# A transformer layer on eight cores: dense passes beside attention issued as four matmuls of 32 output columns

## The diff under test

`dense_mm` takes the place of the single matmul in the six kinds of dense items. Inside `merge`, wherever there are attention items beside them, it splits each pass into four matmuls with 32 of the stationary tile's columns each, which write 32 partitions of the bank each; the moving operand is the same for all four. Without attention beside it a pass stays one matmul. The transposes are not touched. The order of items, which is planned when the program is built, is not changed.

```diff
+        groups = [1]
+
+        def dense_mm(b, lhs, rhs, cch):
+            w = 128 // groups[0]
+            for r in range(0, 128, w):
+                mi = nc.tensor.matmul(out=b[r:r + w], lhsT=lhs[:, r:r + w], rhs=rhs,
+                                      start=(cch == 0), stop=(cch == NCH - 1))
+            return mi
...
-                    mi = nc.tensor.matmul(
-                        out=banks[b], lhsT=xT[g][:, SPW * cch + 128 * u:SPW * cch + 128 * u + 128],
-                        rhs=wtile(wn)[:, 512 * cch:512 * cch + 512],
-                        start=(cch == 0), stop=(cch == NCH - 1))
+                    mi = dense_mm(banks[b], xT[g][:, SPW * cch + 128 * u:SPW * cch + 128 * u + 128],
+                                  wtile(wn)[:, 512 * cch:512 * cch + 512], cch)
...
         def merge(att, den, halves=False):
             part_done = []
+            groups[0] = 4 if att else 1
```

More of the change, by code:

```diff
@@ L345, in run @@
                         yield
-                    mi = nc.tensor.matmul(
-                        out=banks[b], lhsT=wtile(wn)[:, 512 * cch + 128 * (dch % 4):
-                                                         512 * cch + 128 * (dch % 4) + 128],
-                        rhs=xT[g][:, SPW * cch:SPW * cch + SPW],
-                        start=(cch == 0), stop=(cch == NCH - 1))
+                    mi = dense_mm(banks[b], wtile(wn)[:, 512 * cch + 128 * (dch % 4): 512 * cch + 128 * (dch % 4) + 128],
+                                  xT[g][:, SPW * cch:SPW * cch + SPW], cch)
                 t = PE.done(mi, HALF)
@@ L463, in run @@
                         yield
[L464 to L467, removed]
+                    mi = dense_mm(banks[b], QO[g % 2][:, SPW * cch + 128 * u:SPW * cch + 128 * u + 128],
+                                  wtile(wn)[:, 512 * cch:512 * cch + 512], cch)
                 t = PE.done(mi, HALF)
@@ L601, in run @@
                         yield
[L602 to L606, removed]
+                    mi = dense_mm(banks[b][:, 0:n], wtile(wn)[:, 512 * cch + 128 * (kch % 4): 512 * cch + 128 * (kch % 4) + 128],
+                                  xk[:, SPW * cch + v:SPW * cch + v + n], cch)
                 t = PE.done(mi, HALF * n / 512)
@@ L635, in run_r @@
                         yield
[L636 to L639, removed]
+                    mi = dense_mm(banks[b], xr[:, SPW * cch + 128 * u:SPW * cch + 128 * u + 128],
+                                  wtile(wr_n)[:, 512 * cch:512 * cch + 512], cch)
                 t = PE.done(mi, HALF)
@@ L659, in run_v @@
                         yield
[L660 to L663, removed]
+                    mi = dense_mm(banks[b], kact[:, SPW * cch + 128 * u:SPW * cch + 128 * u + 128],
+                                  wtile(wv_n)[:, 512 * cch:512 * cch + 512], cch)
                 t = PE.done(mi, HALF)
```

## The computation

```python
# x: [16, 2048, 1024] f32; 16 heads of 64; causal mask
def attn(x):
    q, k, v = (proj_heads(x, W) for W in (Wq, Wk, Wv))
    p = softmax(q @ k.T / 8 + causal_mask)
    return (p @ v).reshape(b, s, 1024) @ Wo.T
def ffn(x):
    xp = shift_by_one_token(x)               # zeros for the first token
    xr = mu_r * x + (1 - mu_r) * xp
    xk = mu_k * x + (1 - mu_k) * xp
    return sigmoid(xr @ Wr.T) * (square(relu(xk @ Wk.T)) @ Wv2.T)
x = layernorm(x + attn(x))
x = layernorm(x + ffn(x))
```

## Where the time went without the edit

| | before |
|---|---|
| median of 3 runs | 1374.29 us |
| lowest, highest | 1374.26, 1400.73 us |
| profiled execution: time, span of its slowest core | 1375.22, 1373.6 us |
| spans of the 8 cores | 1359.0 to 1373.6 us |
| PE busy | 1227.5 us (89%), 9,899 matmuls |
| PEld busy (overlaps PE) | 521.2 us (38%), 10,052 loads |
| ACT, DVE, POOL busy | 726.8, 650.5, 324.0 us |
| chain of waits | PE 78%, DVE 5%, issue 5%, ACT 4%, DMA 3% |
| DMA | 186.21 MB, 136 GB/s |

### One profiled run, no edit

One profiled execution on the slowest core, in us unless ns is written; L12 is line 12 of the kernel. 1 busy time (PEld: TensorE's weight loads), 2 busy tenths in 40 slices (PEclk: granted clock), 3 DMA queues, 4 the chain that ended last, 5 costly groups with the idle time before them and its releaser, 6 DMA issues.

```text
span 1373.6 us, 27595 instructions; the slowest of 8 cores (1359.0 to 1373.6 us)
## 1 busy us (share of the span) xinstructions
PE 1227.5 (89%) x9899; PEld 521.2 (38%) x10052; DVE 650.5 (47%) x1126; ACT 726.8 (53%) x1004; POOL 324.0 (24%) x440
## 2 busy tenths in 40 slices
PE   4999798989999598999996999999999979799776
PEld 1443243434433233333442444443343323333343
DVE  0015454546635164244176255636572525714696
ACT  1346454465655467666343244656565566867221
POOL 1001134211521104311125311631153110530141
PEclk9999899999999899999998999999999999999988
DMA  9977267963224712127742364434422372322302
GB/s 162 237 190 191 63 163 160 243 208 124 77 79 153 199 70 79 70 78 211 234 143 72 130 213 165 129 127 171 159 84 94 133 228 70 114 73 77 124 32 92
DMA packets 52548, 186.21 MB, mean 136 GB/s; under 512 B 11584, under 2 KB 27840, under 8 KB 36032
## 3 DMA queue, kind: packets, MB, share of 16 engines
q0 software_dynamic: 16416, 119.54, 30.7%
q1 hardware_dynamic: 36000, 64.89, 15.0%
HBM read 159.49 MB, written 31.46 MB: 139 GB/s over the span
## 4 chain that ended last, share of the span: by engine, by line
PE 78%; DVE 5%; issue 5%; ACT 4%; DMA 3%; SPq 3%; POOL 1%; DVEq 0%; ACTq 0%; POOLq 0%
PE DB L346 15%; PE S L712 9%; PE PVb L753 9%; PE DB L464 8%; PE DB L602 8%; PE DB L660 7%; PE DB L636 7%; PE DB L376 7%; PE DEN L776 4%; ACT P L727 4%; SPq L823 3%; DMA rb<-rec 2%; PE DB L503 2%; DVE rec L815 2%; DMA ring<-wq 1%
## 5 line engine op out<-in xcount | busy, mean ns | idle before, releaser
L727 ACT ACTIVATE P<-S 128x1024 bf16<-128x1024 f32 (+3 forms) x640 | 535.3, 899 | 170.5 <-PE S L712 170.1
L712 PE MATMUL S<-QO,Kt 64*128 64x512 bf16 (+3 forms) x1280 | 185.9, 352 | 35.1 <-ACT P L727 34.2
L346 PE MATMUL DB<-xT,ring 128*128 128x512 bf16 x737 | 173.4, 384 | 23.5 <-DMA ring<-wq 19.4
L753 PE MATMUL PVb<-P,Vt 128*32 128x512 bf16 (+3 forms) x2560 | 178.5, 356 | 9.2 <-DVE u_s L813 5.5
L737 DVE TENSOR_TENSOR P<-P,tri_s 128x512 bf16<-128x512 bf16 x128 | 63.6, 498 | 225.7 <-ACT P L727 225.6
L831 POOL TENSOR_TENSOR QO<-u_s,rb 128x512 bf16<-128x512 f32 x63 | 80.9, 1284 | 375.6 <-DMA rb<-rec 266.9
L262 POOL DMA_DIRECT2D ring<-wscr x90 | 52.7, 585 | 372.2 <-PE S L712 208.9
L464 PE MATMUL DB<-ring,QO 128*128 128x512 bf16 x456 | 111.6, 392 | 20.6 <-POOL QO L831 16.2
L776 PE MATMUL DEN<-P,ones 128*32 128x256 bf16 (+1 forms) x2244 | 120.3, 270 | 9.5 <-DVE rec L815 9.5
L602 PE MATMUL DB<-xk,ring 128*128 128x512 bf16 (+1 forms) x461 | 106.4, 382 | 10.3 <-DVE xk L524 7.9
L346 PEld LDWEIGHTS DB<-xT,ring 128*128 128x128 bf16 x768 | 71.3, 98 | 109.7 <-issue 33.2
(11 more groups left out here) (117 smaller groups left out, 1206.8 us busy)
## 6 DMA issues: line engine op xcount, KB each, us to landing
ring<-wscr POOLq DMA_DIRECT2D x90, 1024.0 KB, 5.8
rb<-rec SPq DMA_DIRECT2D x504, 32.0 KB, 2.4
x<-x SPq DMA_DIRECT2D x28, 512.0 KB, 7.3
wscr<-ring SPq DMA_DIRECT2D x14, 1024.0 KB, 10.1
y<-x SPq DMA_DIRECT2D x28, 512.0 KB, 7.0
xT<-xt POOLq DMA_DIRECT2D x6, 1024.0 KB, 10.9
ring<-wq POOLq DMA_DIRECT2D x2, 1024.0 KB, 24.4
kact<-xt POOLq DMA_DIRECT2D x2, 1024.0 KB, 17.9
```

The lines of the kernel that those rows point to most:

```text
L346: mi = nc.tensor.matmul(out=banks[b], lhsT=wtile(wn)[:, 512 * cch + 128 * (dch % 4): 512 * cch + 128 * (dch % 4) + 128], rhs=xT[g][:, SPW ...
L712: mi = nc.tensor.matmul(out=sp[:, 512 * hh:512 * hh + n], lhsT=Kt[r, T * t + 128 * j:T * t + 128 * j + 128], rhs=QO[g % 2][r, SPW * t + q0 ...
L727: tok[("exp", k)] = SE.done(nc.scalar.activation(out=p3[:, :, 0:n], in_=s3, func=AF.Exp, bias=EXP_BIAS, scale=0.125), 0.14 + 2 * n / 1145)
L753: nc.tensor.matmul(out=PVb[r:r + 32, q0:SPW], lhsT=Vt[:, D * j + 128 * t + r:D * j + 128 * t + r + 32], rhs=P[:, p0 + h0:p0 + h0 + SPW - q ...
```

## A guess before measuring

The prediction took TensorE to bound the kernel where the change acts. From 1374 us it took 20 us for the removed changes of form and added 9 us for the pace of split passes: about 1363 us, range 1335 to 1405.

## Timing with the edit

The kernel needs nearly the same time, 0.49% less.

| | before | after |
|---|---|---|
| median of 12 runs each, one chip | 1375.9 us | 1370.66 us |
| ratio after to before | | 0.9951, 95% interval 0.9936 to 0.9967 |
| profiled execution: time, span of its slowest core | 1375.22, 1373.6 us | 1365.98, 1364.4 us |
| spans of the 8 cores | 1359.0 to 1373.6 us | 1347.0 to 1364.4 us |
| instructions of the slowest core | 27,595 | 45,398 |

The kernel is about 7 us faster: 1 - 0.9951 is 0.5% of 1375.9 us. Some executions of either kernel had a lower granted clock on part of the cores and took longer; the medians take them in, the ratio leaves them out.

What follows compares the result with a forecast made beforehand.

Steps and rivals of the forecast that it cites:

- The boundary from the denominators to the dense item goes, 250 times 0.08 us, 20 us: Beside attention, denominators to dense item is no longer a change of form: some 250 times 0.08 us, 20 us less.
- A split pass is level with a whole one to 0.003 us, 9 us more: Dense passes beside attention: split and whole forms level to about 0.003 us on 2,944 passes, say 9 us more.
- A transpose keeps its form, so nothing is saved where one follows: In units where a transpose follows the denominators, no saving; hence some 250 boundaries saved out of 320 units.
- Four times the instructions, sustained, could slow each pass to 0.24 us, for 1413 us: Rival, whole dense items: split passes at 0.24 us, not 0.22, add 59 us, giving 1413; slower by over 2%: 0.26.
- The sum, 1363 us, 11 us down: Whole kernel: 1374 - 20 + 9, about 1363 us; within 2% was given 0.54.

## Afterwards

### Why the prediction was right, and where its sum was off

The main cause of the measured outcome is that TensorE loses about 0.1 us each time the form of its matmuls (rows by columns) changes. The change took that boundary out where a dense item follows the denominators: a round of S, PV, denominators and one dense item went from 3.134 to 3.028 us, and with two and three items it was the same 0.106 us. 167 rounds a core show it, 18.8 us in all; some 10 us of that were lost again elsewhere, by two costs that are told below and by waits. With the boundary moved behind the first pass of each item, the one-item round was back at 3.135 us and each further item of a row cost 0.22 us; that kernel took 1413.13 us against 1380.95. With narrow matmuls of 64 columns in place of 32, which are not the form of the denominators either, the round was back at 3.150 us and the kernel 0.4% slower than before. So it is the sameness of form that gains, and not that the matmuls are narrow.

The Trainium skill says in "TensorEngine Tiling (Array Packing)", section Key Properties, that "Changing tiling mode (not just tile) drains the TensorE". The traces agree that a change of form costs time where a change of tile does not, and put the price at 0.09 to 0.11 us for each boundary met here. They also agree with the same section's note that different tiles can load and multiply in parallel: four loads and four matmuls of a split pass go through in the 0.216 us of a whole one.

- *The boundary from the denominators to the dense item goes, 250 times 0.08 us, 20 us.* Right in kind, and in size by two errors that cancel, which is luck: 250 boundaries were too many and 0.08 us too little. There are 208 at full clock, and each gave 0.106 us, which makes 22 us. 18.8 us came through in the rounds that gained in full; 17 rounds a core with dense items gained little or nothing.
- *A split pass is level with a whole one to 0.003 us, 9 us more.* The term was mis-sized and should have been nought: 0.216 us in either form, with or without attention beside it. It came from a stretch of the kernel before, 3.13 us for 14 matmuls. The starts there are 0.215 to 0.216 us apart, but for 0.226 at the entry and one interval of 0.432 us, where one matmul has no record: 0.224 us was an error of the count. Nor do the two readings support the sign: 0.22 us for a split pass against 0.224 for a whole one would have been a small gain, not 9 us more.
- *A transpose keeps its form, so nothing is saved where one follows.* This step was incomplete. The V items that alternate with the transposes left the transposes' form, which makes two new boundaries around each of them. Rounds with transposes became longer by 3.7 us a core; with only those V items left whole (the kernel took 1366.66 us, against 1368.87 for the change on the same chip) the loss was 0.03 us, and the last matmul started 2.4 us earlier.
- *Four times the instructions, sustained, could slow each pass to 0.24 us, for 1413 us.* It was the right thing to watch, told by the wrong mechanism. No pass got slower. The engine stood still, as it seems for want of instructions, two or three times a core, for 2.0 to 3.2 us in all, mostly where the DMA engines were busy; two traces of the kernel before show none of it, nor does the kernel with only the first pass split, and that with 64 columns 0.2 us. With the 640 passes beside no attention split as well, the first stage alone took 6.4 us more (78.0 against 71.6 us) and the kernel as long as before the change (ratio 1.0004, 0.9974 to 1.0035). That the packets of instructions came late is inferred from the times at which they landed, 0.8 to 1.6 us ahead of the end of every gap; no run made the packets alone faster or slower. They took no longer than others on their way (0.94 us in the median, against 1.04), so they would have started late, and why is open.
- *The sum, 1363 us, 11 us down.* The ratio says 7 us down in the first runs and 10 us in those of the change again (0.9951 and 0.9928). The sum came this near by luck: 9 us were taken off the gain for a cost that is not there, and some 6 to 7 us were lost in two costs that the sum lacked, the transposes' boundaries (3.7 us) and the missing instructions (2.0 to 3.2 us).

What stays open is how the 5.9 us that six rounds a core lost divide into gaps without instructions (3.2 us in that trace, not all in these rounds) and waits that differ from one execution to the next; two traces of the kernel before lie 2.6 us apart at their last matmul.

### What to carry to other kernels

Count the changes of TensorE's form along the order in which it runs, in both directions, and price each at the excess that start-to-start times show (0.1 us here): put work of one form together, or give neighbours the same form, and look at every kind of neighbour before a change is applied to all. A matmul cut into four column parts cost nothing in array time here (0.216 us a pass either way), but it multiplies the instructions; do it only where it removes a boundary, and with care where the DMA engines are busiest, since most of the stretches without instructions lay there. Busy time hides both effects, so set rounds of two traces side by side by their starts.

### What the runs showed of the hardware that was not expected

- The price of a boundary hardly depends on which two forms meet. From the end of the last streamed column to the next start it is 0.098 us from the dense item to S in whole and in 32-column form alike, 0.093 from S to PV, 0.098 from the denominators to a whole pass, 0.096 to a transpose, and 0.096 to a pass of 64 columns; between PV and the denominators, of one form, it is nought, and from the denominators to a dense item of 32 columns as well.
- TensorE can stand for 0.4 to 3.6 us at a time with no record and no wait for a semaphore, as it seems for want of instructions, with the instruction queue moving only 2.51 MB of 187 MB. Programs of 43,492 instructions or more on a core had 1.6 to 5.5 such gaps a core, one of 33,622 two in eight cores, those of 27,595 and 29,956 none. Most lay where the DMA share was 0.72 to 1.00, in stretches whose passes were split.
